# Wide attention: where the row maxima are turned and split, how far ahead they run, and where the rare products stand

## The chip, the core and the metric

The kernel runs on one core of a Trainium2 chip. TensorE (PE in the rows; its weight loads are PEld), VectorE (DVE), ScalarE (ACT), GpSimd (POOL) and SyncE (SP) work side by side and wait for each other only through semaphores. The metric is device time in microseconds (us) of one execution; lower is better. Two executions of the same program differ by some tenths of a per cent.

## What is computed

Two transformer-like layers over 2,048 tokens of 128 features; the change touches one of the four attentions only, the last one, with 16 heads of 64 over all 2,048 keys:

```python
def _L1_attn_b_ref(x, W_Q, b_Q, W_K, b_K, W_V, b_V, W_O, b_O):
    Q = jnp.einsum('btd,hkd->bthk', x, W_Q) + b_Q
    K = jnp.einsum('btd,hkd->bthk', x, W_K) + b_K
    V = jnp.einsum('btd,hkd->bthk', x, W_V) + b_V
    scores = jnp.einsum('bqhk,bshk->bhqs', Q, K) / jnp.sqrt(jnp.asarray(d_head, x.dtype))
    attn = jax.nn.softmax(scores, axis=-1)
    out_h = jnp.einsum('bhqs,bshk->bqhk', attn, V)
    return jnp.einsum('bqhk,hdk->bqd', out_h, W_O) + b_O
...
x = x + _L1_attn_b_ref(_layernorm(x, axis=-1), ...)
```

## The kernel before

`wide_attention` (from line 1431) is the stage. Features lie on the partitions, so q and k of a head are [64, 2048]. Each is kept as a half-precision high part (`qq`, `kh`) and a half-precision remainder (`ql`, `kk`), so that half-precision products give the scores.

**Phases and steps.** The stage runs 32 phases p, two per head: h = p // 2 is the head, b = p % 2 the half of 1,024 queries. Even phases are b = 0. A phase has eight steps i, and a step handles two key tiles of 128 keys. In a step TensorE makes, in this order:

- four score pieces (`score`, lines 1559 and 1560; 128 keys x 512 queries each, two products per piece) into a ring of three PSUM banks (`SRING`). ScalarE turns each into exponentials (line 1743, into `wi_pr`), and the fourth piece of a step waits for the first exponential of that step;
- two maxima tiles (`maxima`, lines 1601 and 1603): rough scores of 128 queries against 1,024 keys, for a later phase. VectorE reduces each to one column of `wi_pmax` (line 1768). A phase needs 16 of them (`NM`);
- `apply` of the first key tile, then of the second (line 1571): exponentials times values, summed in one PSUM bank.

GpSimd adds each key tile's exponentials into `wi_acc` (line 1534, 15 adds a phase, operands and result all in SBUF) for the softmax denominators.

**Rare products.** Besides the maxima, a few products come once or twice a head: `project_qk` (line 1579; four matrix products of the next head's q and k, taken by ScalarE in line 1690), `project_v` (line 1589, taken in 1696), `turn` (line 1610), `sums` (line 1618, column sums of `wi_acc`) and `project_out` (line 1627). Before, TensorE makes a rare product between the two `apply` calls of a step.

**The order and its slots.** The maxima and the rare products share two PSUM slots of two banks each, in turn, in the order of one list (`order`, built from `entries_of`). Product e may be written only when product e-2 has been taken by the engine that reads it (`slot`); so TensorE, which works strictly in its order, stands still when VectorE or ScalarE is late with a slot.

**From maxima to scores.** When the 16 columns are there, VectorE reduces them to 8 (`wi_rmax`), scales them (`wi_nmax`, 1776), makes a half-precision part (1780) and its remainder (1782), all in SBUF; TensorE turns the two parts with a half-precision identity (`turn`), ScalarE copies the result to `wi_mt` (1704), and two DMAs on SP's queue lay it as two rows into `wi_ql`, so that the score products subtract the maxima. The first score of a phase waits for these rows.

**Where things stand before.** The maxima run `EARLY` = 4 tiles ahead: at step 5 the last two of the next phase are taken, and `turn` follows in step 6. In an even phase `project_qk` of the next head stands in steps 0 and 1; ScalarE casts q and k in four parts of 64 rows after steps 2 to 5 (line 1714, `cast_part`); VectorE subtracts the casts for the remainders (`cut_q`, line 1789, in step 4; `cut_k`, line 1794, in step 6). In odd phases `project_v` stands in step 3 (heads 0 to 11). In each phase the previous phase's `sums` stand in step 2, VectorE's reciprocal (line 1801, PSUM to `wi_rc`) in step 2, the product of context and reciprocal (`normalise`, line 1809, two SBUF operands) in step 3, `project_out` and its addition to `XT` (line 1816) in step 5.

Of the kernel before, what the change touches and what calls it, by code (L numbers as in the profile page):

```python
# [12 lines left out]
ALU = mybir.AluOpType  # L13
# [1417 lines left out]
def wide_attention(k, w):  # L1431
# [10 lines left out]
    NM, EARLY = 2 * TH, 4  # L1442
# [3 lines left out]
    def entries_of(p):  # L1446


        h, b = divmod(p, 2)
        for i in range(STEPS):  # L1450
            for j in (2 * i, 2 * i + 1):
                q, m = (p + 1, EARLY + j) if EARLY + j < NM else (p + 2, EARLY + j - NM)
                if q < NPH:
                    yield i, ("v", "max", q, m)
            if b == 0 and h + 1 < H and i < 2:
                yield i, ("a", "qk", h + 1, i)
            if b == 1 and i == 3 and h // GH + 1 < H // GH:
                yield i, ("a", "value", h // GH + 1, h % GH)
            if p and i == 2:
                yield i, ("v", "sum", p - 1, 0)  # L1460
            if p and i == 5:
                yield i, ("v", "out", p - 1, 0)
            if p + 1 < NPH and i == 6:
                yield i, ("a", "turn", p + 1, 0)

    opening = [("a", "qk", 0, i) for i in range(2)] + [("a", "value", 0, i) for i in range(GH)]
    opening += [("v", "max", 0, m) for m in range(NM)] + [("v", "max", 1, m) for m in range(2)]
    opening += [("a", "turn", 0, 0)] + [("v", "max", 1, m) for m in range(2, EARLY)]
    order = opening + [key for p in range(NPH) for _, key in entries_of(p)] + [("v", "sum", NPH - 1, 0), ("v", "out", NPH - 1, 0)]
# [8 lines left out]
    cast, cut, shifted, maxed = (k.sig(n) for n in ("wi_cast", "wi_cut", "wi_shifted", "wi_maxed"))  # L1478
    ctx_out, inverted, normed, biased = (k.sig(n) for n in ("wi_ctx_out", "wi_inverted", "wi_normed", "wi_biased"))
    cleared = k.sig("wi_cleared")  # L1480
    with ExitStack() as ctx:
# [9 lines left out]
        rc = k.sb("wi_rc", [P, BANK], ctx=ctx)  # L1491
# [3 lines left out]
        nmax = k.sb("wi_nmax", [P, TH], ctx=ctx)  # L1495
        mparts = k.sb("wi_mparts", [P, MAX_PARTS, TH], F16, ctx=ctx)
        mt = k.sb("wi_mt", [MAX_PARTS * TH, P], F16, ctx=ctx)
        bias = k.sb("wi_bias", [P, 1], ctx=ctx)

        def bank(key):  # L1500
            return SLOTB + 2 * (number[key] % 2)

# [8 lines left out]
        with nc.Block() as block:  # L1511
            @block.sync
            def _(sp):
                for p in range(NPH):
                    sp.wait_ge(took_a.sem, took_a.base + taken["a"][number["a", "turn", p, 0] + 1])
                    h, b = divmod(p, 2)
                    for i in range(MAX_PARTS):
                        sp.dma_start(ql[HD + i:HD + i + 1, h % 2, b * HALF:(b + 1) * HALF], mt[i * TH:(i + 1) * TH, :]
                                     ).then_inc(shifted.sem, 16)
                sp.wait_ge(shifted.sem, shifted.base + 16 * MAX_PARTS * NPH)  # L1520
# [16 lines left out]
            def _(pe):  # L1537
# [68 lines left out]
                def turn(p):  # L1606

                    out = slot(("a", "turn", p, 0))
                    pe.wait_ge(maxed.sem, maxed.base + 4 * (p + 1))
                    nc.tensor.matmul(out[0:MAX_PARTS * TH, 0, 0:P], mparts[:, :, :].rearrange("p a t -> p (a t)"),  # L1610
                                     w["identh"][:, :], start=True, stop=True).then_inc(given.sem, 1)
# [10 lines left out]
                def project_out(p):  # L1622

                    out = slot(("v", "out", p, 0))
                    pe.wait_ge(normed.sem, normed.base + p + 1)
# [373 lines left out]
```

## Time and profile before

| | us |
|---|---|
| median of 3 runs | 3581.99 (3570.09 to 3589.02) |
| the profiled execution | 3573.39, of which its span from first to last instruction is 3571.4 |
| TensorE busy in the span | 3021.1 (85%) |
| VectorE, ScalarE, GpSimd busy | 2567.4, 2210.1, 1521.9 |

The span has the other stages up to about 2,030 us; the wide attention's phases run from 2083.01 us (the first score) to about 3,490 us, and the last layernorm and feed-forward part follow. Times in the rows are microseconds from the span's start unless marked ns. A busy engine is one that executes; an idle stretch stands in square brackets before the instruction that ended it, with the engine and line that released it. The granted clock of TensorE (PEclk) is 1.00 at its upper level, 2.4 GHz, and 0.50 at its lower one, 1.2 GHz.

### The profile page before, as it was taken

Reading aid. Unit: us, or ns where it says so; the run is one execution under the profiler, and the core shown is the slowest. Engines: PE = TensorE matmul, PEld = TensorE weight load, DVE = VectorE, ACT = ScalarE, POOL = GpSimd, SP = SyncE. Lnnn points to the kernel's source line nnn. Section 1 sums busy time; section 2 is a strip of 40 time slices with the busy share of each in tenths; the row PEclk is TensorE's granted clock in tenths of the full one; section 3 lists DMA queues with packets and bytes.
Section 4 is the critical chain, followed back from the end, with each engine's and each line's share of the span. In section 5 each row is a group of like instructions: output and inputs, shape, how many; then the busy total and the mean of one; then the engine's idle time right before and its main releaser. Section 6 shows DMA issues by size and latency. Waiting matters only on the chain. (4 is left out here: it accounts for less than half of the span.)

```text
span 3571.4 us, 43491 instructions
## 1 busy us (share of the span) xinstructions
PE 3021.1 (85%) x14543; PEld 896.4 (25%) x14543; DVE 2567.4 (72%) x2981; ACT 2210.1 (62%) x3933; POOL 1521.9 (43%) x1255
## 2 busy tenths in 40 slices
PE   2899995289999658888886789999999999999996
PEld 1233332123333221111112522222222222222223
DVE  3888853578776359999998467777777777777754
ACT  1577772157777349999995555555555555555554
POOL 1265320111111000000000358888888888888894
PEclk7899997589999765555555789999999999999997
DMA  3122100311111021111110000000000000000000
GB/s 122 61 88 83 61 25 25 97 41 56 55 51 37 25 49 16 18 13 17 16 13 0 1 1 1 1 0 1 1 1 1 1 1 1 1 1 1 1 1 12
DMA packets 75636, 88.80 MB, mean 25 GB/s; under 512 B 48756, under 2 KB 58999, under 8 KB 74424
## 3 DMA queue, kind: packets, MB, share of 16 engines
q1 hardware_dynamic: 75416, 86.36, 10.1%
q8 instruction: 110, 1.80, 0.2%
q14 instruction: 78, 0.64, 0.1%
q0 software_dynamic: 32, 0.00, 0.0%
HBM read 67.97 MB, written 17.83 MB: 24 GB/s over the span
## 5 line engine op out<-in xcount | busy, mean ns | idle before, releaser
L1534 POOL TENSOR_TENSOR wi_acc<-wi_acc,wi_pr 128x1024 f32<-128x1024 f32 x448 | 1089.7, 2432 | 209.5 <-ACT wi_pr L1743 160.6
L1743 ACT ACTIVATE wi_pr<-ps,d_undo 128x512 f32<-128x512 f32 x1024 | 623.9, 688 | 400.0 <-PE ps L1560 399.5
L1768 DVE TENSOR_REDUCE wi_pmax<-ps 128x1 f32<-128x1024 f32 x512 | 599.6, 1213 | 373.1 <-PE ps L1603 373.1
L691 ACT ACTIVATE na_pr<-ps 128x512 f32<-128x512 f32 (+3 forms) x1280 | 602.7, 538 | 231.8 <-PE ps L575 189.8
L730 DVE TENSOR_REDUCE na_pmax<-ps 128x8 f32<-128x1024 f32 x480 | 568.3, 1219 | 136.3 <-PE ps L624 130.4
L1043 PE MATMUL ps<-di_qs,di_ks 72*128 72x512 bf16 x1024 | 529.1, 621 | 92.1 <-ACT ps L1071 27.8
L1054 DVE TENSOR_REDUCE di_m_head<-ps 128x1 f32<-128x1024 f32 x512 | 580.7, 1216 | 19.7 <-PE ps L1043 17.2
L1071 ACT ACTIVATE ps<-ps,di_m_head 128x1024 f32<-128x1024 f32 x512 | 557.1, 1088 | 30.2 <-DVE di_m_head L1054 30.2
L1571 PE MATMUL ps<-wi_pr,wi_v 128*64 128x512 f32 x2048 | 548.7, 631 | 1.2 <-ACT wi_ou L1721 0.5
L558 POOL TENSOR_SCALAR_AFFINE_SELECT na_pr<-na_pr 128x128 f32<-128x128 f32 x512 | 149.3, 292 | 693.6 <-ACT na_pr L691 693.6
L1559 PE MATMUL ps<-wi_qq,wi_kk 128*128 128x512 f16 x1024 | 399.7, 390 | 0.9 <-DMA wi_ql<-wi_mt 0.9
L1560 PE MATMUL ps<-wi_ql,wi_kh 66*128 66x512 f16 x1024 | 394.0, 385 | 0.0
L222 POOL TENSOR_TENSOR ln_rs<-ln_ve,nhalf 128x4 f32<-128x4 f32 x32 | 32.3, 1009 | 846.7 <-DVE ln_nm L216 845.4
L575 PE MATMUL ps<-na_qs,na_ks 75*128 75x512 bf16 (+7 forms) x1280 | 341.3, 356 | 13.3 <-DMA na_qs<-na_mt 7.4
L593 PE MATMUL ps<-na_pr,na_vs 128*32 128x256 f32 (+3 forms) x3712 | 338.1, 426 | 0.6 <-POOL na_pr L558 0.6
L624 PE MATMUL ps<-na_ks,na_qs 64*128 64x512 bf16 (+2 forms) x832 | 205.9, 324 | 148.6 <-DMA na_ks<-k_parts 119.1
L1601 PE MATMUL ps<-wi_kh,wi_qq 64*128 64x512 f16 x512 | 170.9, 393 | 78.6 <-DVE XT L1816 56.4
L1043 PEld LDWEIGHTS ps<-di_qs,di_ks 72*128 72x128 bf16 x1024 | 67.6, 110 | 552.7 <-ACT ps L1071 534.3
L624 PE MATMUL ps<-na_kd,na_qd 64*128 64x512 bf16 (+2 forms) x832 | 205.9, 324 | 0.0
L1559 PEld LDWEIGHTS ps<-wi_qq,wi_kk 128*128 128x128 f16 x1024 | 100.5, 98 | 388.2 <-issue 226.9
L1571 PEld LDWEIGHTS ps<-wi_pr,wi_v 128*64 128x64 f32 x2048 | 115.3, 138 | 247.6 <-issue 169.8
L1603 PE MATMUL ps<-wi_kk,wi_qq 64*128 64x512 f16 x512 | 171.0, 393 | 0.0
(262 smaller groups left out, 2910.7 us busy)
## 6 DMA issues: line engine op xcount, KB each, us to landing
q_parts<-na_qp SPq DMA_DIRECT2D x9, 512.0 KB, 3.8
k_parts<-na_kp SPq DMA_DIRECT2D x9, 512.0 KB, 4.1
na_qs<-q_parts SPq DMA_DIRECT2D x48, 96.0 KB
na_ks<-k_parts SPq DMA_DIRECT2D x48, 96.0 KB
bf_table<-f_up SPq DMA_DIRECT2D x9, 512.0 KB, 4.6
bf_table<-f_down SPq DMA_DIRECT2D x9, 512.0 KB, 5.7
di_qs<-dq_parts SPq DMA_DIRECT2D x144, 32.0 KB
di_ks<-dk_parts SPq DMA_DIRECT2D x144, 32.0 KB
```

The lines of the kernel that those rows point to most:

```text
L624: mm = nc.tensor.matmul(ps[:, at + half, col:col + count * P], q_side[r, b, i * P:(i + 1) * P], k_side[r, b, first * P:(first + count) * P ...
L691: nc.scalar.activation(pr[:, (h * TT + t) % PRING, q:q + m], ps[:, (h * NP + n) % SRING, 0:m], ACT.Exp).then_inc(exped.sem, 1)
L730: nc.vector.tensor_reduce(to, ps[:, b:b + 2, :].rearrange("p a (n l) -> p (a n) l", l=P), AX.X, ALU.max).then_inc(max_out.sem, 1)
L1043: mm = nc.tensor.matmul(ps[:, HB * (n % SLOTS) + j, :], ks[0:rows, b, c * P:(c + 1) * P], qs[0:rows, b, chunk(HB * half + j)], start=True, ...
L1054: nc.vector.tensor_reduce(m_head[:, b, n:n + 1], ps[:, at:at + HB, :], AX.XY, ALU.min).then_inc(lowest.sem, 1)
L1071: nc.scalar.activation(piece, piece, ACT.Exp, bias=m_head[:, b, n:n + 1], scale=-1.0, accum_out=t_head[:, b, n:n + 1]).then_inc(exped.sem, 1)
L1534: nc.gpsimd.tensor_tensor(acc[:, p % 2, :], so_far, pr[:, n % PRING, :], ALU.add).then_inc(summed.sem, 1)
L1559: nc.tensor.matmul(out, kk[:, h % 2, t * P:(t + 1) * P], qq[:, h % 2, q], start=True, stop=False)
L1560: nc.tensor.matmul(out, kh[:, h % 2, t * P:(t + 1) * P], ql[:, h % 2, q], start=False, stop=True).then_inc(scored.sem, 1)
L1571: mm = nc.tensor.matmul(ps[g * HD:(g + 1) * HD, CTXB, :], v, lanes(pr[:, n % PRING, :], g), start=(t == 0), stop=(t == TT - 1), tile_posit ...
L1743: nc.scalar.activation(pr[:, t % PRING, c * BANK:(c + 1) * BANK], ps[:, index % SRING, :], ACT.Exp, scale=w["d_undo"][:, h:h + 1]).then_in ...
L1768: nc.vector.tensor_reduce(pmax[:, j:j + 1], take(("v", "max", p, j)), AX.XY, ALU.max).then_inc(took_v.sem, 1)
```

## The change

- The list of rare products is built by `step_of(p, i)`, which names what stands between the scores and the two `apply` calls (maxima) and what stands **after both** of them (rare products). In the step after `sums` one of the two maxima moves behind the `apply` calls too.
- The maxima run six tiles ahead (`EARLY` 6), so the last two of a phase come in step 4. `turn` moves from step 6 to 5, `project_out` from 5 to 4.
- `turn` multiplies the fp32 `wi_rmax` with the fp32 identity. VectorE, no longer ScalarE, takes it: it scales from PSUM into the half-precision part and makes the remainder from PSUM in a second instruction. The scaling, cast and subtraction in SBUF go.
- The reciprocal is written to the second bank of its own PSUM slot, and the product with the context follows at once; the slot is given back after that product.
- `project_qk` moves from steps 0 and 1 of the even phase to steps 6 and 7 of the odd phase before it; `cast_part` to the ends of steps 0 to 3; `cut_q` from step 4 to step 1; `project_v` from step 3 to step 0 of the odd phase. The casts keep their 64 rows. The first head's preparation differs by a step.
- Semaphore counts are passed on at the stage's end; nothing else of the program changes.

```diff
-    NM, EARLY = 2 * TH, 4
+    NM, EARLY = 2 * TH, 6
+    SUM_AT, OUT_AT, TURN_AT = 2, 4, 5
...
+    def step_of(p, i):
...
+        ahead = [(p + 1, EARLY + j) if EARLY + j < NM else (p + 2, EARLY + j - NM) for j in (2 * i, 2 * i + 1)]
+        between = [("v", "max", q, m) for q, m in ahead if q < NPH]
+        after = []
+        if i == SUM_AT + 1:
+            after += between[1:]
+            between = between[:1]
+        if p == 0 and i < 2:
+            after.append(("a", "qk", 1, i))
+        if b == 1 and h + 2 < H and i >= STEPS - 2:
+            after.append(("a", "qk", h + 2, i - STEPS + 2))
+        if b == 1 and i == 0 and h // GH + 1 < H // GH:
+            after.append(("a", "value", h // GH + 1, h % GH))
+        if p and i == SUM_AT:
+            after.append(("v", "sum", p - 1, 0))
+        if p and i == OUT_AT:
+            after.append(("v", "out", p - 1, 0))
+        if p + 1 < NPH and i == TURN_AT:
+            after.append(("v", "turn", p + 1, 0))
+        return between, after
...
-                    nc.tensor.matmul(out[0:MAX_PARTS * TH, 0, 0:P], mparts[:, :, :].rearrange("p a t -> p (a t)"),
-                                     w["identh"][:, :], start=True, stop=True).then_inc(given.sem, 1)
+                    nc.tensor.matmul(out[0:TH, 0, 0:P], rmax[:, :], w["ident"][:, :], start=True, stop=True
+                                     ).then_inc(given.sem, 1)
...
                         for n in range(4 * i, 4 * i + 4):
                             score(p, n)
-                        for at, key in mine:
-                            if at == i and key[1] == "max":
-                                maxima(key[2], key[3])
+                        for key in between:
+                            extra(key)
                         apply(p, 2 * i)
-                        for at, key in mine:
-                            if at == i and key[1] != "max":
-                                extra(key)
                         apply(p, 2 * i + 1)
+                        for key in after:
+                            extra(key)
...
+                            first = 0 if p else 1
+                            if b == 0 and h + 1 < H and first <= i < first + 4:
+                                cast_part(h + 1, i - first)
...
+                def take_turn(p):
...
+                    nc.vector.tensor_scalar(mt[:, 0, :], got, -1.0 / UNIT, None, ALU.mult).then_inc(halved.sem, 1)
+                    dve.wait_ge(halved.sem, halved.base + p + 1)
+                    nc.vector.scalar_tensor_tensor(mt[:, 1, :], got, -1.0 / UNIT, mt[:, 0, :], ALU.mult, ALU.subtract
+                                                   ).then_inc(took_v.sem, 1)
...
-                    nc.vector.reciprocal(rc[:, :], got[:, 0, :]).then_inc(took_v.sem, 1)
...
+                    nc.vector.reciprocal(got[:, 1, :], got[:, 0, :]).then_inc(inverted.sem, 1)
+                    dve.wait_ge(inverted.sem, inverted.base + p + 1)
...
-                    nc.vector.tensor_tensor(cn[:, :], ou[:, :], rc[:, :], ALU.mult).then_inc(normed.sem, 1)
+                    nc.vector.tensor_tensor(cn[:, :], ou[:, :], got[:, 1, :], ALU.mult).then_inc(took_v.sem, 1)
...
-                        if b == 0 and h + 1 < H and i == 4:
+                        if b == 0 and h + 1 < H and i == (1 if p else 2):
                             cut_q(h + 1)
```

In the program of before, VectorE of an even phase (the second head's first half) goes from the reciprocal of step 2 through steps 3 to 6 as follows; `wi_cn` is the normalised context, `wi_ql` with `wi_qkt` is `cut_q`, `wi_kk` with `wi_qkt` is `cut_k`.

```order
1036 L1801 RECIPROCAL wi_rc<-ps 128x512
1037 L1768 TENSOR_REDUCE wi_pmax<-ps 128x1 x2
1038 L1809 TENSOR_TENSOR wi_cn<-wi_ou,wi_rc 128x512
1039 L1768 TENSOR_REDUCE wi_pmax<-ps 128x1 x2
1040 L1789 TENSOR_TENSOR wi_ql<-wi_qkt,wi_qq 64x2048
1041 L1768 TENSOR_REDUCE wi_pmax<-ps 128x1 x2
1042 L1773 TENSOR_REDUCE wi_rmax<-wi_pmax 128x8
1043 L1776 TENSOR_SCALAR wi_nmax<-wi_rmax 128x8
1044 L1780 CAST wi_mparts<-wi_nmax 128x8
1045 L1782 TENSOR_TENSOR wi_mparts<-wi_nmax,wi_mparts 128x8
1046 L1816 TENSOR_TENSOR XT<-XT,ps 128x4x128 x2
1047 L1768 TENSOR_REDUCE wi_pmax<-ps 128x1 x2
```

The same phase in the changed program, from the maxima of the steps before it: the first row's eight reductions end with the two of step 1.

```order
1033 L1774 TENSOR_REDUCE wi_pmax<-ps 128x1 x8
1034 L1800 TENSOR_TENSOR wi_ql<-wi_qkt,wi_qq 64x2048
1035 L1774 TENSOR_REDUCE wi_pmax<-ps 128x1 x2
1036 L1811 RECIPROCAL ps<-ps 128x512
1037 L1816 TENSOR_TENSOR wi_cn<-wi_ou,ps 128x512
1038 L1774 TENSOR_REDUCE wi_pmax<-ps 128x1 x4
1039 L1781 TENSOR_REDUCE wi_rmax<-wi_pmax 128x8
1040 L1823 TENSOR_TENSOR XT<-XT,ps 128x4x128 x2
1041 L1774 TENSOR_REDUCE wi_pmax<-ps 128x1 x2
1042 L1790 TENSOR_SCALAR wi_mt<-ps 8x128
1043 L1792 SCALAR_TENSOR_TENSOR wi_mt<-ps,wi_mt 8x128
```

`cut_q` now stands ahead of the two reductions of step 2 and so ahead of the reciprocal; three small instructions between the last maximum and the addition to `XT` are gone, and two that read PSUM stand a step later.

ScalarE around the start of an even phase in the program of before (`wi_ou` is the copy of the finished context, the 64x2048 rows are `cast_part`):

```order
1086 L1743 ACTIVATE wi_pr<-ps,d_undo 128x512 x6
1087 L1721 ACTIVATE wi_ou<-ps 128x512
1088 L1743 ACTIVATE wi_pr<-ps,d_undo 128x512 x2
1089 L1690 ACTIVATE wi_qkt<-ps,d_bias,d_by 128x1024
1090 L1743 ACTIVATE wi_pr<-ps,d_undo 128x512 x4
1091 L1690 ACTIVATE wi_qkt<-ps,d_bias,d_by 128x1024
1092 L1743 ACTIVATE wi_pr<-ps,d_undo 128x512 x4
1093 L1714 ACTIVATE wi_qq<-wi_qkt 64x2048
```

And in the changed program:

```order
1081 L1701 ACTIVATE wi_qkt<-ps,d_bias,d_by 128x1024
1082 L1746 ACTIVATE wi_pr<-ps,d_undo 128x512 x4
1083 L1701 ACTIVATE wi_qkt<-ps,d_bias,d_by 128x1024
1084 L1746 ACTIVATE wi_pr<-ps,d_undo 128x512 x2
1085 L1725 ACTIVATE wi_ou<-ps 128x512
1086 L1746 ACTIVATE wi_pr<-ps,d_undo 128x512 x2
1087 L1718 ACTIVATE wi_qq<-wi_qkt 64x2048
1088 L1746 ACTIVATE wi_pr<-ps,d_undo 128x512 x4
```

Each take of `wi_qkt` now stands directly ahead of the exponentials of the step that follows, the second one ahead of those of the new phase, and the casts begin one step's exponentials later.

## Rows read from the trace of the kernel before

**Rows 1.** Windows: us, then busy us (count): PE, PEld, DVE, ACT, POOL; PEclk; DMA.

```profile
2083.01:3453.10 1370.09, 1289.07 (x5440) 356.69 (x5440) 990.78 (x767) 784.63 (x1155) 1125.41 (x464) 0.98 0.00 1
2705.22:2752.46 47.24, 43.52 (x179) 11.76 (x178) 36.17 (x27) 30.03 (x40) 37.51 (x16) 0.96 0.00 1
2752.46:2793.99 41.53, 40.03 (x180) 11.60 (x178) 28.71 (x25) 21.14 (x35) 35.28 (x15) 1.00 0.00 0
2745.40:2748.80 3.40, 3.40 (x10) 0.82 (x9) 3.37 (x2) 0.31 (x2) 2.34 (x1) 0.50 0.01 1
...
3318.00:3326.00 8.00, 7.28 (x34) 2.01 (x35) 5.28 (x6) 2.88 (x6) 6.95 (x4) 1.00 0.01 2
```

**Rows 2.** Timeline, TensorE: start, duration, engine, line; the first score of two plain steps.

```profile
2757.08 0.39 PE L1559 MATMUL ps<-wi_qq,wi_kk 128*128 128x512 f16 x1
...
2761.41 0.39 PE L1559 MATMUL ps<-wi_qq,wi_kk 128*128 128x512 f16 x1
```

**Rows 3.** Timeline, TensorE, around `project_qk`, `sums` and `project_out`.

```profile
2714.24 1.08 PE L1571 MATMUL ps<-wi_pr,wi_v 128*64 128x512 f32 x4
2715.42 1.99 PE L1579 MATMUL ps<-XN,d_qk 128*128 128x512 f32 x4
2717.34 1.08 PE L1571 MATMUL ps<-wi_pr,wi_v 128*64 128x512 f32 x4
...
2721.99 1.08 PE L1618 MATMUL ps<-wi_acc,ones 128*64 128x512 f32 x4
2722.90 1.03 PE L1571 MATMUL ps<-wi_pr,wi_v 128*64 128x512 f32 x4
...
2781.83 1.13 PE L1627 MATMUL ps<-wi_cn,d_o 64*128 64x512 f32 x4
```

**Rows 4.** Timeline, TensorE: maxima tiles that waited for VectorE.

```profile
2726.53 0.39 PE L1601 MATMUL ps<-wi_kh,wi_qq 64*128 64x512 f16 x1 [0.35 <-DVE wi_rc L1801]
...
2744.18 0.39 PE L1601 MATMUL ps<-wi_kh,wi_qq 64*128 64x512 f16 x1 [2.89 <-DVE XT L1816]
...
2787.16 0.39 PE L1601 MATMUL ps<-wi_kh,wi_qq 64*128 64x512 f16 x1 [0.94 <-DVE XT L1816]
...
3230.01 0.58 PE L1601 MATMUL ps<-wi_kh,wi_qq 64*128 64x512 f16 x1 [1.78 <-DVE XT L1816]
...
3318.72 0.39 PE L1601 MATMUL ps<-wi_kh,wi_qq 64*128 64x512 f16 x1 [1.27 <-DVE XT L1816]
```

**Rows 5.** Timeline, VectorE.

```profile
2723.11 3.36 DVE L1801 RECIPROCAL wi_rc<-ps 128x512 f32<-128x512 f32 x1
...
2738.21 2.23 DVE L1776 TENSOR_SCALAR wi_nmax<-wi_rmax 128x8 f32<-128x8 f32 x1
...
2746.41 3.62 DVE L1794 TENSOR_TENSOR wi_kk<-wi_qkt,wi_kk 64x2048 f16<-64x2048 f32 x1
...
2759.43 2.36 DVE L1768 TENSOR_REDUCE wi_pmax<-ps 128x1 f32<-128x1024 f32 x2 [2.26 <-PE ps L1603]
```

**Rows 6.** Timeline, GpSimd, three of its adds.

```profile
2738.07 2.35 POOL L1534 TENSOR_TENSOR wi_acc<-wi_acc,wi_pr 128x1024 f32<-128x1024 f32 x1
...
2745.54 2.34 POOL L1534 TENSOR_TENSOR wi_acc<-wi_acc,wi_pr 128x1024 f32<-128x1024 f32 x1
...
2761.57 2.34 POOL L1534 TENSOR_TENSOR wi_acc<-wi_acc,wi_pr 128x1024 f32<-128x1024 f32 x1
```

**Rows 7.** Timeline, ScalarE: a take of `wi_qkt`, a step's four exponentials.

```profile
2717.45 1.20 ACT L1690 ACTIVATE wi_qkt<-ps,d_bias,d_by 128x1024 f32<-128x1024 f32 x1 [2.60 <-PE ps L1579]
...
2757.72 2.42 ACT L1743 ACTIVATE wi_pr<-ps,d_undo 128x512 f32<-128x512 f32 x4 [1.71 <-PE ps L1560]
```

**Rows 8.** Lines of the program: count, shortest, median, longest in ns, shapes.

```profile
L1696 ACT ACTIVATE wi_v<-ps x16: 1000/1023/1024, 2052.3 to 3128.2; 128x1024 f32<-128x1024 f32 x16
...
L1809 DVE TENSOR_TENSOR wi_cn<-wi_ou,wi_rc x32: 691/2661/2786, 2150.4 to 3500.3; 128x512 f32<-128x512 f32 x32
...
L1816 DVE TENSOR_TENSOR XT<-XT,ps x64: 673/676/689, 2164.4 to 3503.9; 128x512 f32<-128x512 f32 x64
```

More of the change, by code:

```diff
@@ L1466, in wide_attention @@
     opening = [("a", "qk", 0, i) for i in range(2)] + [("a", "value", 0, i) for i in range(GH)]
-    opening += [("v", "max", 0, m) for m in range(NM)] + [("v", "max", 1, m) for m in range(2)]
-    opening += [("a", "turn", 0, 0)] + [("v", "max", 1, m) for m in range(2, EARLY)]
-    order = opening + [key for p in range(NPH) for _, key in entries_of(p)] + [("v", "sum", NPH - 1, 0), ("v", "out", NPH - 1, 0)]
+    opening += [("v", "max", 0, m) for m in range(NM)] + [("v", "turn", 0, 0)] + [("v", "max", 1, m) for m in range(EARLY)]
@@ L1470, in wide_attention @@
+    body = [key for p in range(NPH) for i in range(STEPS) for part in step_of(p, i) for key in part]
+    order = opening + body + [("v", "sum", NPH - 1, 0), ("v", "out", NPH - 1, 0)]
     number = {key: n for n, key in enumerate(order)}
@@ L1501, in bank, with normed @@
             return SLOTB + 2 * (number[key] % 2)
+        def normed(p):
+            return took_v.base + taken["v"][number["v", "sum", p, 0] + 1]
         def lanes(x, g):
@@ L1817, in take_out, with take_entry @@
                     done.then_inc(took_v.sem, 1)
+                def take_entry(key):
+                    _, kind, n, i = key
+                    if kind == "max":
+                        take_maximum(n, i)
+                        if i == NM - 1:
+                            maxima_of_tiles(n)
+                    elif kind == "turn":
+                        take_turn(n)
+                    elif kind == "sum":
+                        normalise(n)
+                    else:
+                        take_out(n)
                 dve.wait_ge(biased.sem, biased.base + 1)
@@ L1824, in _ @@
                 cut_k(0)
-                for j in range(NM):
-                    take_maximum(0, j)
-                maxima_parts(0)
-                for j in range(EARLY):
-                    take_maximum(1, j)
+                for key in opening:
+                    if key[0] == "v":
+                        take_entry(key)
                 dve.wait_ge(biased.sem, biased.base + 3)
```

112 lines of the change are left out of this document (37 added, 75 removed).

## The prediction

> **What bounds the kernel now.** I read the windows first. From the first score to the start of the last phase the wide attention takes 1370.09 us, TensorE is busy for 1289.07 of them, the next engine, GpSimd, for 1125.41 [rows 1]. So the stage is worth what TensorE waits for, and what its own order costs it. An even phase takes 47.24 us and an odd one 41.53 [rows 1]; the pattern repeats head after head. A step with nothing but scores, two maxima tiles and two `apply` calls takes 2761.41 - 2757.08 = 4.33 us [rows 2], eight of them 34.64. What an even phase has above that, 12.6 us, is in the timeline of TensorE: two `project_qk`, one `sums`, one `project_out`, one `turn`, and waits. The longest wait is in step 6: a maxima tile waits 2.89 us for the addition to `XT` on VectorE [rows 4]. On VectorE there stand four tiny instructions before that addition, and one over 128x8 elements took 2.23 us [rows 5]. It starts while a GpSimd add runs and ends with it, at 2740.44 against 2738.07 + 2.35 = 2740.42 [rows 6]: it waited for the add, as one more of the four does in this phase. `cut_k` shows the same: start 2746.41, the add running then ends at 2747.88, `cut_k` at 2750.03 [rows 5, 6], so 1.47 us of wait and 2.15 of work. Behind the 2.89 us the granted clock is 0.50 for 3.40 us [rows 1].
>
> **What goes.** In even phases the wait of step 6 goes, 2.89 us. With it goes the slow clock, which cost work as well: 3.40 us at half the clock do what 1.70 would, so 1.7 us is lost at most; I put it at 1.5, since TensorE does not stream all the time. In odd phases a wait of 0.94 goes. The wait of 0.35 behind the reciprocal [rows 4] goes in both, to be replaced (below). Why they go: the maxima of a phase end one step earlier, the three small SBUF instructions are gone, and those in their place read PSUM, as the addition to `XT` does: 64 of those took 673 to 689 ns [rows 8] though GpSimd was busy 82% of the time [rows 1]; the product of context and reciprocal, from SBUF twice, took 691 ns at best and 2661 at the median [rows 8]. So I put that product at 0.69 us, the two of `turn` (8 partitions, 128 elements) at 0.2 to 0.3 each.
>
> The Trainium skill, page "VectorE: DVE Perf Modes", section "The TRN2 errata — SBUF-src ops pay a fixed extra latency per instruction", speaks against reading PSUM: its table gives an operation with a PSUM source 62 cycles more of fixed cost than one with SBUF sources, which at the page's 0.96 GHz is an estimate of 0.065 us each; by it the product would take 0.76 us and the whole change lose some 2 us. The trace does not bear it out: 676 ns from PSUM against 691 from SBUF at the same size [rows 8].
>
> **What moves on TensorE.** A rare product between two `apply` calls waits for the first maxima tile of its step: `project_qk` starts 1.18 us behind the first `apply`, while four products of this shape clear the way for the next in 0.91 (2722.90 - 2721.99) [rows 3]; so some 0.2 is lost, and again for `sums` and `project_out`. Behind both calls the slot is free by then. Their net costs become: `project_qk` 1.92 (2717.34 - 2715.42) plus 0.08 for the switch of tile shape, 2.0; `project_v`, as large, 2.0; `sums` the same 0.91, taken as 0.93; `project_out` 1.13 plus 0.08, 1.2 [rows 3]; `turn`, now fp32 but of 128 columns only, a quarter of `sums` and the switch, 0.35. The second maxima tile of step 3, moved behind both calls, switches shape once more: 0.09.
>
> **What it adds, on ScalarE.** A take of `wi_qkt` begins 0.11 us after TensorE has gone on to the next product (2717.45 against 2717.34), and lasts 1.20 [rows 3, 7]. So far an `apply` lay there. Now the next step's scores do, and their first exponential begins at 1.2 us instead of 0.64 (2757.72 - 2757.08) [rows 7, 2]. The fourth score waits for the first exponential, so the step behind a take of q and k is 0.54 us longer, behind one of v (1.02 us [rows 8]) 0.39. Behind the second take comes the copy of the context as well; I put the start of an even phase at 0.82 above a plain step, where the odd one has 0.29 (2757.08 - 2752.46 - 4.33) [rows 1, 2]. The casts stood behind a step's exponentials before too, and only move; their cover, a step of 4.33 us against 2.42 of exponentials [rows 2, 7], stays.
>
> **What it adds, on VectorE.** First, `sums` holds its slot until reciprocal and product are done: from the next step's first score 0.2 + 3.36 + 0.06 + 0.69 + 0.06 = 4.37 us [rows 5, 8], while the second maxima tile of step 3 is due at 4.19 (a plain step less one maxima tile of 0.23, plus the switch of 0.09). That leaves a wait of 0.18 where there were 0.35.
>
> Second, `cut_q` now stands in step 1, right behind two maxima. In a step whose exponentials begin at E, those maxima end at E + 4.07 (2759.43 + 2.36 against 2757.72), and GpSimd's second add of the step runs from E + 3.85 (2761.57) to E + 6.19 [rows 5 to 7]. `cut_q` reads SBUF twice, as `cut_k` does, so it waits for that add, and works until E + 6.19 + 2.15 = E + 8.34. In step 1 of an even phase E is at 5.15 + 0.64 = 5.79 of the phase, so `cut_q` ends at 14.1. The first maxima tile of step 2 is reduced only then, at 15.35, and its slot is the one that `sums` needs. TensorE reaches `sums` at 5.15 + 4.33 + 4.33 = 13.8. It would stand for **1.55 us** in 14 even phases. Between no wait and the 2.15 us of a full add more, I take the aligned value, since the odd step read here shows the order of the two within 0.2 us. Whether the clock falls behind it is open: after 1.27 us of idle time it stayed at 1.00, after 1.78 the next product took 0.58 us instead of 0.39, as at the lower level [rows 1, 4]. The new stretch, 1.4 of recorded idle, is nearer to 1.27, so I take no loss there.
>
> `cut_k` behind the maxima of step 6 delays only reductions, with a spare slot for 2 us. SP's two row transfers are issued a step earlier and stay hidden: after `turn` two whole steps follow before they are needed.
>
> **The sum.** Even phase: 34.64 + 0.82 start + 0.93 `sums` + 1.55 + 0.27 + 1.2 `project_out` + 0.35 `turn` = 39.75. Odd phase: 34.64 + 0.29 + 2.0 + 0.39 (`project_v`) + 0.93 + 0.27 + 1.2 + 0.35 + 2 x 2.0 + 0.54 (`project_qk`) = 44.6; without `project_v` 42.2. Even phases shrink by 7.5, odd ones grow by 3.1, because q and k moved there. Until the last phase starts: the first phase, whose first steps run at the lower clock and hold q and k, 43.3; 14 even 556.5; 12 odd with `project_v` 535.2; two without 84.4; the last two, in which ScalarE takes nothing for a next head, 42.2 less the 4.5 of q and k, 37.7, and with fewer maxima 37.1. Together 1294.2, against 1370.09 [rows 1]: 75.9 us less. In front of the first score two more maxima tiles (0.5 x 2.36 each) cost some 1.4 beside the rows' transfer; the last phase ends on GpSimd's adds as before. The saving is 74 us: 3573.39 becomes 3499. That execution lies 8.6 us below the median of the runs, 3581.99; on that, **3508 us**.
>
> **The rivals.**
> - *`cut_q` meets no add.* If GpSimd is idle when `cut_q` is due, by 0.2 us in my alignment, the 14 x 1.55 us go too: 3486. For it: the margin is small, and GpSimd's phase depends on when its own adds were delayed. Against: it adds almost without pause [rows 1].
> - *The clock falls behind the new wait.* Then each of the 14 costs the 1.5 us that the old one cost: 21 us, 3529. For it the 1.78 row, against it the 1.27 row [rows 4].
> - *PSUM operands wait for GpSimd as well* (the change doesn't do what it says). The product takes 2.7 us again, now with the slot of `sums` held: 2 us in 30 phases, 3570, no difference. Against: the addition to `XT` never waited [rows 8].
> - *Slower: the reciprocal into PSUM.* No row shows VectorE writing PSUM. ScalarE and VectorE read it without loss, so I take 3.36. Below nothing seems excluded, since a reciprocal costs over 6 ns an element and its output is not what limits it. [...] At twice 3.36 us it is 30 x (3.36 + 1.5) = 146 us, 3654. It decides the sign from 2.5 us more per phase (74 / 30), or 1.0 with the clock.
>
> **How the numbers follow.** Forecast 0.50; no meeting with an add 0.20; clock 0.20; PSUM waits 0.04; slow reciprocal 0.03; other small shifts the rest. The ScalarE delays (14 heads, about 1.4 us each, 20 us) may be hidden or half as large again. The range 3460 to 3550 reaches from the first rival without half of these delays to the clock rival with some 20 us more. Measurements of this kernel can tell about 0.5% (18 us) from no change; below that bound lie forecast, first and second rival: faster 0.93, same 0.04, slower 0.03.
>
> **What would show it.** Right: the wait of step 6 and the clock of 0.50 each head gone; the product at 0.69 us in all phases; even phases of about 39.8 and odd of 44.6; PE idle 1.4 us before `sums` in even phases behind a `cut_q` of some 4.2 us. Wrong: `cut_q` of 2.2 us (first rival), a clock of 0.50 in step 2 (second), the product above 2 us (third), a reciprocal well above 3.36 (fourth); or an odd phase near 43, which says that the takes delay nothing.

## The result, and the profile after

| | before | after |
|---|---|---|
| median of the runs, us | 3581.03 (4 runs) | 3496.45 (4 runs, 3495.74 to 3501.06) |
| after / before | | 0.9775 [0.9753, 0.9797] |
| the profiled execution / its span, us | 3573.39 / 3571.4 | 3501.06 / 3499.1 |
| start of the first score to start of the last phase, us | 1370.09 [rows 1] | 1290.13 |
| an even phase / an odd one with `project_v`, us | 47.24 / 41.53 [rows 1] | 39.76 / 44.02 |

The forecast was 3508 in 3460 to 3550; the kernel ran in 3496.45. The span fell by 72.3 us: the wide attention's phases gave 79.96, the first score comes 5.40 later (2088.41 against 2083.01), and from the start of the last phase to the end it takes 2.3 more (120.6 against 118.3). The two medians lie further apart, 84.6 us, because the profiled execution of before lies below its median and that of after above it.

First the totals of the page and the windows of after, with the same columns as [rows 1]: the stage, its first phase, the even and the odd phase in the place of those shown of before, and the stretch in which the clock was low.

```profile
PE 2982.4 (85%) x14543; PEld 903.9 (26%) x14575; DVE 2440.7 (70%) x2949; ACT 2197.2 (63%) x3901; POOL 1542.4 (44%) x1255
```

```profile
2088.41:3378.54 1290.13, 1244.29 (x5469) 360.24 (x5467) 862.74 (x735) 771.47 (x1124) 1141.90 (x463) 1.00 0.00 1
2088.41:2135.88 47.47, 44.39 (x173) 12.32 (x171) 27.02 (x21) 29.51 (x38) 30.91 (x13) 0.88 0.00 1
2766.42:2806.18 39.76, 37.72 (x172) 10.24 (x170) 30.55 (x25) 28.40 (x38) 33.67 (x14) 1.00 0.00 1
2806.18:2850.20 44.02, 42.99 (x188) 13.39 (x187) 25.88 (x24) 21.89 (x35) 40.32 (x18) 1.00 0.00 1
...
2110.20:2113.60 3.40, 3.40 (x10) 0.74 (x8) 3.40 (x3) 2.48 (x3) 3.26 (x2) 0.50 0.00 0
2113.60:3417.50 1303.90, 1256.61 (x5536) 362.82 (x5534) 858.19 (x731) 778.37 (x1142) 1167.97 (x474) 1.00 0.00 1
```

TensorE's busy time in the stage fell by 45 us (1289.07 to 1244.29), though its products are nearly the same: work at half the clock counts as busy. In e4 below, where that clock is gone and the rare products stand where they stood, it is 1264.71, so some 24 of the 45 us are that part; the rest was not taken apart. Its idle time fell from 81.0 to 45.8. The clock of 0.50 that came once a head [rows 1] is gone from 2113.60 on.

What TensorE waits for, between 2100 and 3400 us: engine and line that waits, what released it, then the total in us, how often, and the longest. Here is before (its line 1601 is a maxima tile):

```profile
PE ps L1601 <- DVE XT L1816: 54.8, 28, 2.9
```

and here is after (line 1572 is a score, 1631 is `sums`):

```profile
PE ps L1572 <- ACT wi_pr L1746: 23.7, 42, 2.5
PE ps L1631 <- DVE wi_pmax L1774: 19.6, 14, 1.4
```

54.8 us behind the addition to `XT` went; 23.7 behind the delayed exponentials and 19.6 behind `cut_q` came. The second row is 14 waits of 1.4, one in each even phase but the first and the last. VectorE's timeline shows it (start, duration, engine, line, idle time before in brackets), from the two reductions of step 1 of the even phase:

```profile
2774.05 2.36 DVE L1774 TENSOR_REDUCE wi_pmax<-ps 128x1 f32<-128x1024 f32 x2 [2.26 <-PE ps L1616]
2776.32 4.36 DVE L1800 TENSOR_TENSOR wi_ql<-wi_qkt,wi_qq 64x2048 f16<-64x2048 f32 x1
2780.61 2.34 DVE L1774 TENSOR_REDUCE wi_pmax<-ps 128x1 f32<-128x1024 f32 x2
2783.00 3.37 DVE L1811 RECIPROCAL ps<-ps 128x512 f32<-128x512 f32 x1
2786.40 0.69 DVE L1816 TENSOR_TENSOR wi_cn<-wi_ou,ps 128x512 f32<-128x512 f32 x1
```

On TensorE, `sums` then waits until the first of the two reductions behind `cut_q` is done, and nothing lowers the clock:

```profile
2778.53 1.94 PE L1584 MATMUL ps<-wi_pr,wi_v 128*64 128x512 f32 x8
2781.87 1.08 PE L1631 MATMUL ps<-wi_acc,ones 128*64 128x512 f32 x4 [1.40 <-DVE wi_pmax L1774]
```

`cut_q` starts at 2776.32, while GpSimd's second add of the step runs, and takes 4.36 us; it ends 2.14 us after that add. The next add takes 4.21 us instead of 2.35, so the two wait for each other (GpSimd's timeline):

```profile
2776.19 2.35 POOL L1547 TENSOR_TENSOR wi_acc<-wi_acc,wi_pr 128x1024 f32<-128x1024 f32 x1
...
2778.68 4.21 POOL L1547 TENSOR_TENSOR wi_acc<-wi_acc,wi_pr 128x1024 f32<-128x1024 f32 x1
```

All 16 of `cut_q`, and the instructions of VectorE that read or write PSUM, by line of the program (count; shortest, median, longest in ns; first and last start; shapes):

```profile
L1800 DVE TENSOR_TENSOR wi_ql<-wi_qkt,wi_qq x16: 2284/4354/4376, 2053.2 to 3274.4; 64x2048 f16<-64x2048 f32 x16
...
L1816 DVE TENSOR_TENSOR wi_cn<-wi_ou,ps x32: 686/687/689, 2155.9 to 3427.9; 128x512 f32<-128x512 f32 x32
...
L1811 DVE RECIPROCAL ps<-ps x32: 3365/3367/3367, 2152.5 to 3424.5; 128x512 f32<-128x512 f32 x32
...
L1790 DVE TENSOR_SCALAR wi_mt<-ps x32: 278/279/280, 2082.6 to 3370.4; 8x128 f16<-8x128 f32 x32
```

The product that took 2661 ns at the median [rows 8] takes 687 in every phase.

### The profile page after: what moved, and what is told of

It reads as the page before. It is cut to its first block and busy times, and to the rows that moved or that the text cites. A ratio compares the mean times of both kernels' runs of the same rounds, so it can differ in the third digit from the quotient of the medians.

```text
span 3499.1 us, 43459 instructions
## 1 busy us (share of the span) xinstructions
PE 2982.4 (85%) x14543; PEld 903.9 (26%) x14575; DVE 2440.7 (70%) x2949; ACT 2197.2 (63%) x3901; POOL 1542.4 (44%) x1255
## 5 line engine op out<-in xcount | busy, mean ns | idle before, releaser
L1547 POOL TENSOR_TENSOR wi_acc<-wi_acc,wi_pr 128x1024 f32<-128x1024 f32 x448 | 1108.8, 2475 | 97.8 <-ACT wi_pr L1746 38.3
L1584 PE MATMUL ps<-wi_pr,wi_v 128*64 128x512 f32 x2048 | 508.2, 610 | 1.6 <-ACT wi_ou L1725 0.5
L1572 PE MATMUL ps<-wi_qq,wi_kk 128*128 128x512 f16 x1024 | 394.1, 385 | 23.7 <-ACT wi_pr L1746 23.7
L575 PEld LDWEIGHTS ps<-na_qs,na_ks 75*128 75x128 bf16 (+1 forms) x1280 | 94.0, 97 | 290.3 <-ACT na_pr L691 217.8
```

Of the source, the lines that this page charges most:

```text
L575: mm = nc.tensor.matmul(out, ks[0:KROWS, h % BUFS, t * P:(t + 1) * P], qs[0:KROWS, h % BUFS, q:q + m], start=True, stop=True)
L1547: nc.gpsimd.tensor_tensor(acc[:, p % 2, :], so_far, pr[:, n % PRING, :], ALU.add).then_inc(summed.sem, 1)
L1572: nc.tensor.matmul(out, kk[:, h % 2, t * P:(t + 1) * P], qq[:, h % 2, q], start=True, stop=False)
L1584: mm = nc.tensor.matmul(ps[g * HD:(g + 1) * HD, CTXB, :], v, lanes(pr[:, n % PRING, :], g), start=(t == 0), stop=(t == TT - 1), tile_posit ...
```

## The experiments

The theory: an instruction of VectorE with two SBUF operands waits for GpSimd's running add (the rows under e4 show two kinds with one such operand that do as well) and one that reads PSUM does not; the change removes such waits from `turn` and `normalise` and puts one back, through `cut_q`. The rivals: the maxima that run further ahead bring the gain; the place of the rare products brings it. Seven kernels were run against before, whose median beside them was 3569.40 us (e1 to e4) and 3570.06 (e5 to e7); so ratios are compared, and the stage times of the traces. The time of a phase, or of a step, below runs from its first score on TensorE to the first score of the next.

**e1: `cut_q` in the odd phase.** The changed kernel, with

```diff
-                        if b == 0 and h + 1 < H and i == (1 if p else 2):
+                        if b == 1 and h + 1 < H and i == 0:
                             cut_q(h + 1)
```

> The changed kernel with one edit: VectorE's cut_q of the next head stands in step 0 of the odd phase, no longer in step 1 of the even one. Theory (cut_q waits for a GpSimd add, and so holds up the maxima tile whose slot the sums need): step 2 of the even phases falls from 6.86 to 5.2 us, even phases from 39.75 to 38.1, odd phases stay at 44.0 although cut_q still takes 4.3 us there, because two whole steps lie between it and the next product that needs its slot; 14 x 1.67 = 23 us less than the changed kernel's 3496, some 3473. Rival 1 (the wait ahead of the sums has another cause in step 2): step 2 stays at 6.86, 3496. Rival 2 (the wait only moves): even phases 38.1, odd phases 45.6, 3496.

Measured: 3471.22 us, 0.973 [0.9715, 0.9745]. The windows, the stage and the even phase (columns as above):

```profile
2080.73:3348.26 1267.53, 1241.48 (x5468) 361.31 (x5467) 845.50 (x735) 771.83 (x1124) 1144.36 (x462) 1.00 0.00 1
2747.45:2785.59 38.14, 37.50 (x171) 10.33 (x170) 26.36 (x24) 28.41 (x38) 32.44 (x14) 1.00 0.00 1
```

The stage lost 22.6 us against after; the even phase 1.62, all of it in step 2 (6.86 to 5.24). The odd phase takes 44.03 as in the changed kernel, though `cut_q` meets adds there too (3.21 us in the one shown, where 4.3 had been expected); VectorE's timeline of the next odd phase:

```profile
2790.34 3.21 DVE L1800 TENSOR_TENSOR wi_ql<-wi_qkt,wi_qq 64x2048 f16<-64x2048 f32 x1
2794.87 2.36 DVE L1774 TENSOR_REDUCE wi_pmax<-ps 128x1 f32<-128x1024 f32 x2 [1.32 <-PE ps L1616]
```

Behind it VectorE is idle for 1.32 us before the next maxima tile, so nobody waits. The wait that the change added is worth 23 us, and it came from the place of `cut_q`.

**e2: the product again from SBUF.** The changed kernel, with the reciprocal in an SBUF tile:

```diff
+        rc = k.sb("wi_rc", [P, BANK], ctx=ctx)
...
-                    nc.vector.reciprocal(got[:, 1, :], got[:, 0, :]).then_inc(inverted.sem, 1)
+                    nc.vector.reciprocal(rc[:, :], got[:, 0, :]).then_inc(inverted.sem, 1)
...
-                    nc.vector.tensor_tensor(cn[:, :], ou[:, :], got[:, 1, :], ALU.mult).then_inc(took_v.sem, 1)
+                    nc.vector.tensor_tensor(cn[:, :], ou[:, :], rc[:, :], ALU.mult).then_inc(took_v.sem, 1)
```

> The changed kernel, but the reciprocal goes to SBUF and the product with the context reads SBUF twice; order and slots as changed. Theory (a product from PSUM does not wait for GpSimd, one from SBUF twice does): the product takes 2.7 us in most phases instead of 0.69, the slot of the sums is held 2 us longer, step 3 goes from 4.58 to some 6.5 us in 30 phases: 60 us more, 3556, and more if the clock falls behind the wait. Rival (the source makes no difference; the product is short now because GpSimd pauses where it stands): 0.7 us, 3496.

Measured: 3525.87 us, 0.989 [0.9867, 0.9913]; the stage 1325.16, 35 more than after. The product by its line, then VectorE and TensorE in step 3 of the same even phase:

```profile
L1817 DVE TENSOR_TENSOR wi_cn<-wi_ou,wi_rc x32: 692/1854/2691, 2145.2 to 3453.3; 128x512 f32<-128x512 f32 x32
```

```profile
2793.75 3.36 DVE L1812 RECIPROCAL wi_rc<-ps 128x512 f32<-128x512 f32 x1
2797.15 2.04 DVE L1817 TENSOR_TENSOR wi_cn<-wi_ou,wi_rc 128x512 f32<-128x512 f32 x1
...
2799.24 0.39 PE L1615 MATMUL ps<-wi_kh,wi_qq 64*128 64x512 f16 x1 [1.40 <-DVE wi_cn L1817]
```

Same sizes, same place, and only the second operand differs: 1854 ns against 687 at the median, and step 3 grows from 4.58 to 5.93 us (even) and 5.73 (odd, with `project_v`; the two without have 4.65, and products of 0.76 and 0.78 us). The direction is the theory's; its size is not: the product stands at another point of GpSimd's cycle than before, where it took 2661 ns, and in most phases waits for an add for 1.2 to 1.4 us only.

**e3: the rare products between the two `apply` calls.** The changed kernel, with

```diff
                         apply(p, 2 * i)
-                        apply(p, 2 * i + 1)
                         for key in after:
-                            extra(key)
+                            if key[1] != "max":
+                                extra(key)
+                        apply(p, 2 * i + 1)
+                        for key in after:
+                            if key[1] == "max":
+                                extra(key)
```

> The changed kernel, but the rare products stand between the two apply calls of their step again; all else, steps included, as changed. Theory (behind both calls a product waits for no slot, but ScalarE's takes then delay the next step's exponentials): projections of q, k and v get cheaper by about 0.2 us each (0.65 or 0.47 of delay gone, 0.25 of slot wait back), sums, project_out and turn dearer by about 0.2 each, and the sums come 0.93 us earlier and so wait 0.93 longer behind cut_q: per head 0.93 + 6 x 0.2 - 3 x 0.22, some 1.4, times 15 is 21 us more, 3517. Rival 1 (the slot waits were the point of the placement, the delays of ScalarE nothing): 9 x 0.25 per head more and the 0.93, 45 us, 3541. Rival 2 (ScalarE's delays weigh more than the slots): below 3496.

Measured: 3519.82 us, 0.9871 [0.9853, 0.989]; the stage 1319.83. The wait ahead of `sums` grows to 2.25 us, since `sums` is due 0.9 us earlier. Twice the same wait, in the second and in the third even phase (TensorE), and the windows of these two phases and of the 3.40 us behind the first wait:

```profile
2185.13 1.08 PE L1631 MATMUL ps<-wi_acc,ones 128*64 128x512 f32 x4 [2.25 <-DVE wi_pmax L1778]
...
2272.26 1.08 PE L1631 MATMUL ps<-wi_acc,ones 128*64 128x512 f32 x4 [2.25 <-DVE wi_pmax L1778]
```

```profile
2170.34:2212.41 42.07, 39.55 (x173) 10.45 (x171) 30.57 (x23) 27.69 (x38) 34.93 (x15) 0.96 0.00 1
2257.47:2297.99 40.52, 38.00 (x172) 10.09 (x171) 30.47 (x23) 27.59 (x38) 34.43 (x15) 1.00 0.00 1
...
2186.10:2189.50 3.40, 3.40 (x11) 0.69 (x8) 3.35 (x2) 0.62 (x1) 2.39 (x2) 0.50 0.02 5
```

The clock fell behind it in four even phases of 14 (at 2186.1, 2701.5, 3213.5 and 3298.9 us), and those took 42.07 to 42.17 us where the others took 40.52: 1.55 to 1.65 for one stretch of 0.50, as the prediction had put it at 1.5. The stage grew by 29.7 us where some 21 had been expected; 6.3 of it lie in these four phases. In the second step of an odd phase nothing waits for a take any more (4.33 instead of 4.80), yet the phase grows by 1.04: with the products between the calls, steps 0, 2, 4, 5 and 6 each lose 0.3 to 0.5.

**e4: the turn alone.** The kernel before, with nothing of the change but `turn` in fp32, taken and split by VectorE from PSUM (its core; the maxima four tiles ahead, the rare products, the casts and `cut_q` where they were):

```diff
-                yield i, ("a", "turn", p + 1, 0)
+                yield i, ("v", "turn", p + 1, 0)
...
-                    nc.vector.tensor_scalar(nmax[:, :], rmax[:, :], -1.0 / UNIT, None, ALU.mult).then_inc(maxed.sem, 1)
...
-                    nc.vector.tensor_copy(mparts[:, 0, :], nmax[:, :]).then_inc(maxed.sem, 1)
...
-                    nc.vector.tensor_tensor(mparts[:, 1, :], nmax[:, :], mparts[:, 0, :], ALU.subtract).then_inc(maxed.sem, 1)
...
+                    nc.vector.tensor_scalar(mt[:, 0, :], got, -1.0 / UNIT, None, ALU.mult).then_inc(halved.sem, 1)
...
+                    nc.vector.scalar_tensor_tensor(mt[:, 1, :], got, -1.0 / UNIT, mt[:, 0, :], ALU.mult, ALU.subtract
+                                                   ).then_inc(took_v.sem, 1)
```

> The kernel before with one part of the change: the maxima are turned in fp32 and scaled and split by VectorE from PSUM. Four tiles ahead, steps, places of the rare products, cut_q, reciprocal and product all as before. Theory (the small SBUF instructions ahead of the addition to XT, waiting for GpSimd, made the wait of step 6 and the fall of the clock): the 2.89 and the 0.94 us waits go, no clock of 0.50 remains, even phases 47.24 - 4.45 = 42.8, odd 41.53 - 1.1 = 40.4; 15 x 4.45 + 16 x 1.1 = 84 us less than before, some 3497: as much as the whole change. Rival (it takes the six tiles and the moved products as well): the wait of step 6 stays at 1 us or more, 3540 or above.

Measured: 3494.65 us, 0.9793 [0.9779, 0.9807], whose interval overlaps that of the whole change. The windows, stage and even phase, and VectorE where [rows 5] had the slow small instruction:

```profile
2082.81:3373.18 1290.37, 1264.71 (x5470) 350.32 (x5471) 884.69 (x736) 777.30 (x1124) 1153.25 (x463) 1.00 0.00 1
2754.01:2797.12 43.11, 42.12 (x180) 11.43 (x178) 30.54 (x25) 29.80 (x39) 35.91 (x15) 1.00 0.00 1
```

```profile
2786.79 0.17 DVE L1765 TENSOR_REDUCE wi_rmax<-wi_pmax 128x8 f32<-128x16 f32 x1
2786.88 1.27 DVE L1810 TENSOR_TENSOR XT<-XT,ps 128x512 f32<-128x512 f32 x2
...
2792.46 0.27 DVE L1773 TENSOR_SCALAR wi_mt<-ps 8x128 f16<-8x128 f32 x1
```

The stage takes 1290.37 us; with the whole change it takes 1290.13. The addition to `XT` follows the last reduction at once, step 6 of the even phase takes 5.04 us instead of 8.71, and no head has a clock of 0.50. So this one part alone is worth as much as the whole change.

What stood between that reduction and the addition in the kernel before is the scaling, the cast and the subtraction, here with the reduction ahead of them, as lines of the program:

```profile
L1773 DVE TENSOR_REDUCE wi_rmax<-wi_pmax x32: 169/170/171, 2077.9 to 3443.9; 128x8 f32<-128x16 f32 x32
...
L1776 DVE TENSOR_SCALAR wi_nmax<-wi_rmax x32: 171/1004/2242, 2078.1 to 3444.1; 128x8 f32<-128x8 f32 x32
...
L1780 DVE CAST wi_mparts<-wi_nmax x32: 170/173/2360, 2078.3 to 3444.7; 128x8 f16<-128x8 f32 x32
...
L1782 DVE TENSOR_TENSOR wi_mparts<-wi_nmax,wi_mparts x32: 166/2236/2248, 2078.5 to 3444.9; 128x8 f16<-128x8 f32 x32
```

The scaling and the cast read one SBUF operand only, and took up to 2242 and 2360 ns where 171 and 170 are possible; the reduction, from SBUF too, never took more than 171. So in these runs two SBUF operands are not the only case that waits. In the even phases it is the scaling and the subtraction that are long, in most odd ones the cast, and each long one ends 0.02 to 0.03 us after an add of GpSimd. That the gain lies in these three and not in the change of engine for `turn`, which e4 makes as well, is read from the rows and was not run apart.

All the rest of the change together moves 3.4 us per head out of the even phases (43.12 to 39.75) and 3.2 into the odd ones (40.82 to 44.02).

**e5: also ScalarE's products between the calls.** e1, and the products that ScalarE takes (`project_qk`, `project_v`) stand between the two `apply` calls again, those for VectorE behind both:

```diff
                         apply(p, 2 * i)
+                        for key in after:
+                            if key[0] == "a":
+                                extra(key)
                         apply(p, 2 * i + 1)
                         for key in after:
-                            extra(key)
+                            if key[0] == "v":
+                                extra(key)
```

> The changed kernel with cut_q in step 0 of the odd phase, and the products that ScalarE takes (projections of q, k and v) between the two apply calls again; those that VectorE takes stay behind both. Theory (a take right ahead of the next step's exponentials costs 0.65 us for q and k, 0.47 for v; a wait for a slot only 0.25): steps 6 and 7 of the odd phase and the even step 0 after them fall from 6.15 + 6.80 + 5.27 to 6.57 + 6.57 + 4.62, the odd steps 0 and 1 from 6.45 + 4.80 to 6.57 + 4.33; the first phase loses some of its 2.5 us wait. 14 x 0.46 + 12 x 0.35 + 3, some 13 us below the run with cut_q moved alone: ratio to before about 0.969. Rival (the earlier place only trades one wait for another, now that cut_q stands in odd step 0 ahead of the slot of v's projection): within 3 us of the run with cut_q moved alone, 0.973.

Measured: 3459.15 us, 0.969 [0.9675, 0.9706], faster than both kernels. The windows, and the start of the same even phase on ScalarE and on TensorE:

```profile
2083.20:3335.95 1252.75, 1246.04 (x5468) 354.94 (x5467) 844.70 (x735) 775.97 (x1124) 1144.42 (x462) 1.00 0.00 1
2740.11:2777.59 37.48, 37.41 (x173) 10.34 (x171) 26.36 (x24) 27.61 (x38) 32.62 (x14) 1.00 0.00 1
```

```profile
2739.20 1.20 ACT L1705 ACTIVATE wi_qkt<-ps,d_bias,d_by 128x1024 f32<-128x1024 f32 x1 [2.60 <-PE ps L1592]
2740.75 1.27 ACT L1750 ACTIVATE wi_pr<-ps,d_undo 128x512 f32<-128x512 f32 x2 [0.34 <-PE ps L1573]
...
2739.09 1.08 PE L1584 MATMUL ps<-wi_pr,wi_v 128*64 128x512 f32 x4
2740.11 0.39 PE L1572 MATMUL ps<-wi_qq,wi_kk 128*128 128x512 f16 x1
```

The take lies beside the second `apply` again and is over before the first exponential is due, for which ScalarE waits 0.34 us; the fourth score waits no more, and the phase starts with 4.62 instead of 5.27. A product of q and k costs its own step 0.42 us more (6.57 against 6.15) and spares the next one 0.65. Against e1 the even phases give 0.66, the first phase 3.84 (47.51 to 43.67), the odd ones with `project_v` 0.17 (the two without lose as much): together 14.8 us of stage. TensorE is now busy for all but 6.7 us of it (1252.75 less 1246.04).

**e6: no adds to meet.** The changed kernel with its first GpSimd add of each phase only (`for t in range(1, 2)` for `range(1, TT)`, and the counts to match).

> The changed kernel with GpSimd's adds left out but for the first of each phase, so the softmax denominators lack 14 of 16 key tiles; all instructions of the other engines stand as they were. Theory (cut_q and cut_k wait for a running add): cut_q takes 2.2 to 2.3 us in every head instead of 4.36, cut_k too, step 2 of the even phases 5.2 instead of 6.86, even phases 38.1, the stage's 31 phases together some 1267 instead of 1290, and the end of the stage some 6 us shorter since no add is waited for. Rival (cut_q is long for another reason, its own reads or writes): 4.3 us and 6.86 remain, only the end is shorter.

Measured: 3461.32 us in one execution; the stage 1266.07, against 1267.53 of e1 (1.3 of the difference lies in the first phase). `cut_q`, in its place of the changed kernel:

```profile
L1800 DVE TENSOR_TENSOR wi_ql<-wi_qkt,wi_qq x16: 2273/2274/2284, 2048.2 to 3246.0; 64x2048 f16<-64x2048 f32 x16
```

All 16 take 2.27 us: the 2.1 us above that in the changed kernel are the wait for an add. The program has no semaphore between `cut_q` and an add, and the wait lies inside the instruction: engines here wait for each other in a second way, beside semaphores. Without adds the even phases take 38.13, as with `cut_q` moved away (38.14); so GpSimd costs the even phases of the changed kernel nothing else. The Trainium skill, page "SBUF — State Buffer", section "SBUF: two separate sides", says that GpSimd and a VectorE operation with two SBUF inputs, or in a mode that uses two ports, take turns on one pair of ports, which the first to start holds for its whole instruction. These runs agree for two inputs: 2274 ns without adds and 4354 with them for `cut_q`, 687 with a PSUM operand and 1854 without one for the product, and 4.21 us instead of 2.35 for the add behind `cut_q`. Whether the scaling and the cast of before ran in such a mode, no row shows.

**e7: four tiles ahead.** The changed kernel, with

```diff
-    NM, EARLY = 2 * TH, 6
-    SUM_AT, OUT_AT, TURN_AT = 2, 4, 5
+    NM, EARLY = 2 * TH, 4
+    SUM_AT, OUT_AT, TURN_AT = 2, 4, 6
```

> The changed kernel with the maxima four tiles ahead again and turn in step 6; all else as changed. Theory (once VectorE splits from PSUM, the last two maxima may come a step later at no cost, since project_out and its addition stand a step earlier): phases as in the changed kernel, 39.75 and 44.0, at most 0.5 us more where cut_k follows the turn in step 6; ratio to before 0.977 to 0.980. Rival (six tiles ahead is what removed the wait of step 6): a wait of 1 us or more comes back in step 6, some 40 us, 0.989.

Measured: 3484.97 us, 0.9765 [0.9748, 0.9782]. The intervals of this and of the whole change overlap; the stage takes 1285.94 against 1290.13. Even phases are as they were (39.76), odd ones 0.31 shorter (43.71), and no wait comes back in step 6. Running six tiles ahead brings nothing here: once the split reads PSUM, four tiles do as well, as e4 shows too.

## Why the prediction was right, and where it missed

**The forecast's case held, with its even phase to the hundredth.** Even phases: 39.75 forecast, 39.75 measured (14 of them, 39.74 to 39.78). Within it the terms missed both ways: the start 0.82 became 0.94 (5.27 - 4.33), `sums` 0.93 became 0.86, the wait behind `cut_q` 1.55 became 1.67 (with `sums`, 6.86 - 4.33 = 2.53), step 3's 0.27 became 0.25, `project_out` 1.2 became 1.06, `turn` 0.35 became 0.32. The mechanism of each term held, but the agreement to the hundredth is luck: the parts are off by 0.02 to 0.14, in both directions.

**What goes** went: the waits of 2.89 and 0.94 and the clock of 0.50 in each head. e4 sizes it alone: 4.12 us per even phase, against the prediction's 2.89 + 1.5. But the prediction named two causes, the maxima that end a step earlier and the small SBUF instructions that go. The second is enough: e4 has the gain without the first, and e7 loses nothing without it. Whether the first alone would have done it was not run.

**`cut_q`** waited for the second add of the step, with 4.36 us where the alignment of the two gave about 4.2, and e1 and e6 show both the cause and its price: 22.6 and 24.1 us of stage (1.2 of the latter in the first phase), against 14 x 1.55 = 21.7. That settles the first rival (no meeting: e1 and e6 stand for its time). The second, a slow clock behind the wait, did not come with 1.4 us of idle time; with 2.25 it came in 4 of 14 (e3). So the step "nearer to 1.27" held, and the margin was not wide.

**The reciprocal into PSUM** takes 3367 ns; the fourth rival, which was the one on the slower side, is out. PSUM operands don't wait (687 ns); the third is out too. The fourth rival also had the clock fall for 1.0 us more per phase: e2 has waits of 1.2 to 1.4 us in step 3 of 24 phases, and the clock stayed at 1.00 behind all of them. The page of the Trainium skill that the prediction weighed ("VectorE: DVE Perf Modes", section "The TRN2 errata — SBUF-src ops pay a fixed extra latency per instruction") gave an estimate of 0.76 us for the product, the 0.691 of [rows 8] and the page's difference; measured are 0.687, and 0.692 at best from SBUF (e2), so the measurement decides. Had PSUM operands waited, it would not have been as dear as that rival said: e2 has all of its wait in `normalise`, and loses 35 us of stage, not 60, because the prediction took the 2.7 us of the old place for the new one.

**The first phase missed.** Forecast 43.3, measured 47.47. The step that failed: "The casts stood behind a step's exponentials before too, and only move", and their cover stays. That holds where a cast follows a step's exponentials. In the first phase ScalarE takes the second product of q and k and casts at once, ahead of the exponentials of step 2, and these start 3.05 us after the take did (ScalarE's timeline, then TensorE's):

```profile
2105.34 1.21 ACT L1701 ACTIVATE wi_qkt<-ps,d_bias,d_by 128x1024 f32<-128x1024 f32 x1 [3.29 <-PE ps L1592]
2106.57 1.91 ACT L1718 ACTIVATE wi_qq<-wi_qkt 64x2048 f16<-64x2048 f32 x1
2108.39 2.39 ACT L1746 ACTIVATE wi_pr<-ps,d_undo 128x512 f32<-128x512 f32 x4
...
2109.11 0.39 PE L1572 MATMUL ps<-wi_qq,wi_kk 128*128 128x512 f16 x1 [2.51 <-ACT wi_pr L1746]
```

The fourth score waits 2.51 us, and the clock of 0.50 from 2110.20 follows (window above). In e5 the take is early, and the first phase takes 43.67.

**Odd phases: two sizes off, in opposite ways.** Forecast 44.6 and 42.2, measured 44.02 and 41.72. `project_qk` and `project_v` cost 1.82 and 1.83 instead of 2.0 each (6.15 - 4.33, and 6.45 - 4.62): the 1.92 between two starts in [rows 3], with 0.08 added for the switch of shape, was 0.18 too much; the smaller terms named above were 0.26 too much together. The delay behind a take of q and k was 0.65 and not 0.54, behind one of v 0.47 and not 0.39. Over the stage these odd phases gave 7.8 us against the forecast, the last two phases 0.5, the first took 4.2 more, and the total of 1294.2 became 1290.13.

**Around the stage.** The 1.4 us in front of the first score can't be read from these runs: the first score starts at 2088.41 here and at 2080.73 and 2078.89 in e1 and e2, whose opening is the same. And the 8.6 us by which the profiled execution of before lay under its median was carried over to the forecast (3499 + 8.6 = 3508); that of after lay 4.6 above its own. The execution forecast at 3499 took 3501.06, the median 3496.45.

**What the prediction did not see** is that the change beyond the turn nets nothing (1290.13 against 1290.37). It counted the costs one by one, but never set the turn alone against the rest. e1 and e5 price two of the costs: 22.6 us for the wait behind `cut_q`, 14.8 for the takes and the first phase. With both away the stage takes 1252.75, 37.6 less than with the turn alone (1290.37): so much the rest is worth, and 37.4 of it was given back.

## What to carry over

Where VectorE waits for GpSimd, a result left in PSUM and read from there takes the wait away, and costs VectorE itself next to nothing in these runs (the reciprocal 3367 ns instead of 3.36 us); its PSUM slot stays taken until it is read. Look first for the short instructions on the path to a slot, since one of 8 elements per partition took 2.23 us for it [rows 5]. When a product is moved for TensorE's sake, look at what its reader now does ahead of its regular work: a take of 1.2 us beside the second `apply` cost the next step nothing, and ahead of the scores' exponentials cost 0.65. An instruction that must read SBUF twice belongs where its engine is idle behind it, not ahead of a reduction whose slot the next product needs.

## What was not expected of the hardware

The same idle time of TensorE, 2.25 to 2.27 us at the same place of the same program, lowered the granted clock in 4 of 14 heads and left it at 1.00 in 10 (e3). The 1.40 us of the changed kernel never did, while in the kernel before 2.89 us went with a clock of 0.50 in each of 14 heads. In between, the length did not decide: the first wait here, of the kernel before, was followed by a clock of 0.50 (3407.57 to 3410.97), the second, of e2, by 1.00 (2454.06 to 2458.06).

```profile
3407.05 0.39 PE L1601 MATMUL ps<-wi_kh,wi_qq 64*128 64x512 f16 x1 [1.55 <-DVE XT L1816]
...
2454.06 0.39 PE L1615 MATMUL ps<-wi_kh,wi_qq 64*128 64x512 f16 x1 [1.71 <-DVE wi_cn L1817]
```

So such a wait has no single price: in e3 it was 1.55 to 1.65 us more where the clock fell, nothing where it did not. A reciprocal costs VectorE the same whether it writes PSUM (3367 ns) or SBUF (3.36 us [rows 5]).
